# Keys summed over normalised tokens, one batch routed from its residual, and an output tail in halves, in a block of linear attention and experts

## What was changed

The value product per token is gone. The keys, with the decay in them, are summed against the normalised tokens and a column of ones; the 128 x 128 sums are turned, scaled with the modulation and multiplied with the value weights, once per batch, and the shift of the modulation comes in by a bias for the values. The key's relu moves from ScalarE to VectorE, and the key bias is split in three bf16 parts instead of two of fp32r. The router of batch 1 multiplies the turned residual with gate weights that have scale and mean taken in, and applies the reciprocal deviation and a shift to the logits; its normalised rows are made later and all by GpSimd. The first transfers are cut in smaller pieces, two of them issued by ScalarE. The modulation of groups 2 and 3 stands behind the first gelus, so that a gelu follows the exponents. The orders on TensorE, ScalarE and VectorE are new, the scatter of unit 25 becomes one of unit 23, and the last two groups are gated, turned, added and sent out in halves.

```diff
-SCATTERED = (0, 3, 4, 7, 10, 11, 14, 17, 18, 21, 24, 25, 27)
-
-
-WARM = 3
+SCATTERED = (0, 3, 4, 7, 10, 11, 14, 17, 18, 21, 23, 24, 27)
...
-            sp.dma_start(early_sb[:, :], early).then_inc(early_in, 16)
-            sp.dma_start(bk_sb[:, :], bk_row).then_inc(bk_in, 16)
+            sp.dma_start(const_sb[:, 0:P], const[:, 0:P]).then_inc(ident_in, 16)
+            sp.dma_start(early_sb[:, wmod_at:mod_b_at], early[:, wmod_at:mod_b_at]).then_inc(mod_a_in, 16)
+            sp.dma_start(early_sb[:, mod_b_at:], early[:, mod_b_at:]).then_inc(mod_b_in, 16)
             sp.dma_start(group(x_sb, 1), group(x_v, 1)).then_inc(x_in[1], 16)
-            sp.dma_start(const_sb[:, :], const).then_inc(const_in, 16)
-            sp.dma_start(attn_sb[:, :], attn).then_inc(attn_in, 16)
-            for g in range(2, GROUPS):
-                sp.dma_start(group(x_sb, g), group(x_v, g)).then_inc(x_in[g], 16)
+            sp.dma_start(attn_sb[:, D:3 * D], attn[:, D:3 * D]).then_inc(wkv_in, 16)
+            sp.dma_start(attn_sb[:, 0:D], attn[:, 0:D]).then_inc(wq_in, 16)
+            sp.dma_start(group(x_sb, 2), group(x_v, 2)).then_inc(x_in[2], 16)
+            sp.dma_start(const_sb[:, P:], const[:, P:]).then_inc(const_in, 16)
+            sp.dma_start(group(x_sb, 3), group(x_v, 3)).then_inc(x_in[3], 16)
+            sp.dma_start(attn_sb[:, 3 * D:], attn[:, 3 * D:]).then_inc(attn_in, 16)
...
+            for g in RESIDUALS:
+                rows = slice((g % GPB) * GN, (g % GPB + 1) * GN)
+                sp.wait_ge(x1_done, residuals_until(g))
+                sp.dma_start(base_rows[g // GPB][rows, :].rearrange("(t p) d -> p t d", p=P), group(xg, g)).then_inc(base_out, 16)
...
+            for b in range(B):
+                pool.tensor_scalar(wv_shift[:, b, :], col(attn_sb, ATTN, "wv"), modulation(MOD_SA, b), 0.0,
+                                   op0=ALU.mult, op1=ALU.add).then_inc(shift_wv_done, 1)
...
+            act.dma_start(early_sb[:, 0:wmod_at], early[:, 0:wmod_at]).then_inc(early_in, 16)
+            act.dma_start(bk_sb[:, :], bk_row).then_inc(bk_in, 16)
...
-            def key(g):
-                act.wait_ge(k_mm, g + 1)
-                if g >= 2:
-                    act.wait_ge(kv_mm, g - 1)
-                act.activation(k_sb[:, g % 2, :, :], tiled(k_ps), ACT.Relu).then_inc(k_done, 1)
+            def sums_of_keys(b):
+
+                act.wait_ge(sums_mm, (b + 1) * GPB)
+                act.activation(key_sums[:, b, :], key_sums_ps, ACT.Copy).then_inc(key_sums_done, 1)
+
+            def scaled_sums(b):
+                act.wait_ge(key_sumsT_mm, b + 1)
+                act.activation(key_sumsT[:, b, :], key_sumsT_ps, ACT.Copy, scale=scale_a[:, b:b + 1]).then_inc(key_sumsT_done, 1)
...
+            def turned_x1(g):
+                act.wait_ge(x1T_mm, g - GPB + 1)
+                act.activation(group(x1T, g - GPB), tiled(y_ps[g]), ACT.Copy).then_inc(x1T_done, 1)
...
-            normalise_b(2)
-            norm_std(GROUPS + 3)
-            modulated_b(2)
-            modulated_b(GROUPS - 1)
-
-            for b in range(B):
-                act.wait_ge(shift_done, (b + 1) * GPB)
-                at = slice(b * TPB, (b + 1) * TPB)
-                act.activation(expd[:, at, :], shifted[:, at, :], ACT.Exp).then_inc(expd_done, 1)
+            exponents(1)
+            exponents(0)
...
+                    if (c, f) == (0, FT - 1):
+                        modulated_b(2)
+                    elif (c, f) == (1, 0):
+                        modulated_b(3)
...
+            def gate_half(g, h):
+                act.activation(half(moeT, g, h), tiled(acc[g][:, h * GN // 2:(h + 1) * GN // 2]), ACT.Copy,
+                               scale=gate_col(1, g // GPB)).then_inc(moe_act, 1)
...
+                dve.scalar_tensor_tensor(k_sb[:, g % 2, :, :], tiled(k_ps), 0.0, dec_g.to_broadcast([P, GT, D]),
+                                         op0=ALU.max, op1=ALU.mult).then_inc(k_done, 1)
...
+            dve.tensor_tensor(v_bias[:, :, :], tiled(v_shift_ps), col(attn_sb, ATTN, "bv").unsqueeze(1).to_broadcast([P, B, D]),
+                              op=ALU.add).then_inc(v_bias_done, 1)
...
+                key_sum = key_sums[:, b, D:D + 1]
+                dve.wait_ge(key_sums_done, b + 1)
+                dve.wait_ge(v_bias_done, 1)
+                dve.wait_ge(kv_mm, b + 1)
+                dve.scalar_tensor_tensor(kv_full[:, b, :], v_bias[:, b, :], key_sum, kv_ps, op0=ALU.mult, op1=ALU.add)\
+                    .then_inc(kvfull_done, 1)
+                dve.tensor_scalar_mul(kv_heads[:, b, D:D + H], heads, key_sum).then_inc(kv_done, 1)
                 dve.wait_ge(kvfull_done, b + 1)
                 dve.tensor_tensor(kv_heads[:, b, 0:D], kv_full[:, b, :], blocks, op=ALU.mult).then_inc(kv_done, 1)
-
-            def value(g):
-
-                if g >= 2:
-                    dve.wait_ge(kv_mm, g - 1)
-                dec_g = dec[:, (g % GPB) * GT:(g % GPB + 1) * GT].unsqueeze(2)
-                dve.tensor_copy(v_sb[:, g % 2, :, D:D + 1], dec_g).then_inc(v_done, 1)
-                dve.wait_ge(v_mm, g + 1)
-                dve.tensor_tensor(v_sb[:, g % 2, :, 0:D], tiled(v_ps), dec_g.to_broadcast([P, GT, D]),
-                                  op=ALU.mult).then_inc(v_done, 1)
...
+                    logits = raw_logits[:, g, :, :]
+                    dve.tensor_tensor(raw_logits[:, g - GPB, :, :], tiled(y_ps[g][:, 0:GT * E], E),
+                                      rstd[:, (GROUPS + g) * GT:(GROUPS + g + 1) * GT].unsqueeze(2).to_broadcast([P, GT, E]),
+                                      op=ALU.mult).then_inc(raw_steps, 1)
+                    dve.wait_ge(raw_steps, 2 * (g - GPB) + 1)
+                    dve.tensor_tensor(logits, raw_logits[:, g - GPB, :, :], gate_shift[:, :].unsqueeze(1).to_broadcast([P, GT, E]),
+                                      op=ALU.add).then_inc(raw_steps, 1)
...
+            dve.scalar_tensor_tensor(gate_raw[:, :], gate_sums_ps[:, 0:E], -1.0 / D, gate_mod[:, 0, :], op0=ALU.mult, op1=ALU.add)\
+                .then_inc(gated_done, 1)
+            dve.tensor_copy(gate_shift[:, :], gate_sums_ps[:, E:2 * E]).then_inc(gated_done, 1)
...
+            def finish_half(g, h):
+                dve.wait_ge(moeT_mm, GPB + 2 * (g - GPB) + h + 1)
+                dve.tensor_tensor(half(x_sb, g, h), half(base_sb, g, h), tiled(turned_ps[g][h][:, 0:GN // 2]), op=ALU.add).then_inc(y_done, 1)
...
-            def value(g):
-                if g:
-                    pe.wait_ge(v_done, 2 * g)
-                for t in range(GT):
-                    last = pe.matmul(v_ps[:, t * D:(t + 1) * D], hT[:, g * GT + t, :], col(attn_sb, ATTN, "wv"),
-                                     start=True, stop=True)
-                last.then_inc(v_mm, 1)
-
-            def sum_kv(g):
+            def sum_keys(g):
 
                 pe.wait_ge(k_done, g + 1)
-                pe.wait_ge(v_done, 2 * g + 2)
+                if g == 0:
+                    pe.wait_ge(ones_col, 1)
                 if g == GPB:
-                    pe.wait_ge(q_done, GROUPS)
+                    pe.wait_ge(key_sums_done, 1)
                 for t in range(GT):
                     n = (g % GPB) * GT + t
-                    last = pe.matmul(kv_ps[g // GPB][:, 0:D + 1], k_sb[:, g % 2, t, :], v_sb[:, g % 2, t, :],
-                                     start=n == 0, stop=n == TPB - 1)
-                last.then_inc(kv_mm, 1)
-
-            pe.wait_ge(const_in, 16)
-            def keep_busy(bank, n, columns=GN):
-
-                for _ in range(n):
-                    pe.matmul(bank[:, 0:columns], ones[:, 0:P], ones[:, 0:columns], start=True, stop=True)
-
-            transposes(0)
-            keep_busy(warm_ps, 1)
-            pe.wait_ge(attn_in, 16)
-            query(0)
-            transposes(1)
-            pe.wait_ge(bk_steps, 4)
-            key(0)
-            pe.wait_ge(hT_done, 1)
-            transposes(2)
-            value(0)
+                    last = pe.matmul(key_sums_ps, k_sb[:, g % 2, t, :], xhat[:, g * GT + t, :], start=n == 0, stop=n == TPB - 1)
+                last.then_inc(sums_mm, 1)
+
+            def turn_sums(b):
+                pe.wait_ge(key_sums_done, b + 1)
+                if b == 0:
+                    pe.wait_ge(mod_steps, MOD_B)
+                else:
+                    pe.wait_ge(kvfull_done, b)
+                pe.transpose(key_sumsT_ps, key_sums[:, b, 0:D], ident).then_inc(key_sumsT_mm, 1)
+
+            def values_of(b):
+
+                pe.wait_ge(key_sumsT_done, b + 1)
+                pe.matmul(kv_ps, key_sumsT[:, b, :], col(attn_sb, ATTN, "wv"), start=True, stop=True).then_inc(kv_mm, 1)
...
+            def turn_x1(g):
+                pe.wait_ge(x1_done, residuals_until(g))
+                for t in range(GT):
+                    last = pe.transpose(y_ps[g][:, t * P:(t + 1) * P], xg[:, g * GT + t, :], ident)
+                last.then_inc(x1T_mm, 1)
+
+            def route_x1(g):
```

(148 more changed lines are left out.)

356 lines of the change are left out of this document (213 added, 143 removed).

## What the kernel has to compute

```python
mod = (silu(c) @ wmod).reshape(2, 6, 1, -1)             # sa, ca, ga, sb, cb, gb; ga, gb kept >= 0.25 in size
h = layernorm(x) * (1 + ca) + sa
q, k, v = h @ W_q.T + b_q, h @ W_k.T + b_k, h @ W_v.T + b_v   # 16 heads of 8
qf, kf = relu(q) * dec, relu(k) * dec                   # dec = exp(-n / N)
KV, Ksum = einsum('bhnd,bhne->bhde', kf, v), kf.sum(axis=2)
out = einsum('bhnd,bhde->bhne', qf, KV) / (einsum('bhnd,bhd->bhn', qf, Ksum) + 1e-6)
x = x + ga * (out @ W_o.T + b_o)
h = layernorm(x) * (1 + cb) + sb
scores = softmax(h @ gate_w.T)                          # 16 experts
topk_w, topk_idx = top_k(scores.T, 128)                 # in each batch, for each expert
y = sum over experts of topk_w * ((gelu(x_tok @ Wg.T) * (x_tok @ Wu.T)) @ Wd.T), added at topk_idx
x = x + gb * (y + shared expert(h))
```

## Where the time went without the edit

| | |
|---|---|
| measured time, median of 3 (lowest, highest) | 159.59 us (158.14, 161.25) |
| time of the profiled execution | 157.98 us |
| its span | 156.2 us |
| TensorE busy | 146.2 us, 94% |
| VectorE busy | 103.3 us, 66% |
| ScalarE busy | 72.1 us, 46% |
| GpSimd busy | 82.8 us, 53% |
| TensorE's share of the chain that ended last | 65% |

### One profiled run, no edit

How to read it: one execution, slowest core, us unless ns; L and a number is a source line. 1 busy time by engine, 2 the same in 40 slices (tenths; PEclk the granted TensorE clock), 3 DMA queues, 4 the chain that set the end, 5 groups by cost and what they waited for, 6 DMA issues and landing times.

```text
span 156.2 us, 2749 instructions
## 1 busy us (share of the span) xinstructions
PE 146.2 (94%) x912; PEld 111.1 (71%) x912; DVE 103.3 (66%) x351; ACT 72.1 (46%) x167; POOL 82.8 (53%) x87
## 2 busy tenths in 40 slices
PE   6999999999798999999999999999999999999990
PEld 3547987998474544444438999989998989888860
DVE  2698555789856999999855727455572745275772
ACT  3447332143769767100385545455554545345410
POOL 0264094020331777700377878787878787785500
PEclk9999999999999999999999999999999999999999
DMA  4999000024181300010022465664655657434667
GB/s 158 317 389 393 24 4 0 0 67 139 45 253 38 36 2 0 0 21 0 16 64 56 140 131 151 140 166 76 202 84 164 129 127 165 134 59 47 140 181 222
DMA packets 18753, 17.49 MB, mean 112 GB/s; under 512 B 3490, under 2 KB 15524, under 8 KB 18740
## 3 DMA queue, kind: packets, MB, share of 16 engines
q1 hardware_dynamic: 15812, 14.04, 29.2%
q0 software_dynamic: 2928, 3.29, 12.9%
HBM read 13.19 MB, written 4.13 MB: 111 GB/s over the span
## 4 chain that ended last, share of the span: by engine, by line
PE 65%; DVE 9%; DMA 7%; issue 6%; POOL 6%; ACT 5%; SPq 1%; POOLq 0%; DVEq 0%; ACTq 0%
PE psum L1250 14%; PE psum L1095 7%; PE psum L1263 7%; PE psum L1274 7%; PE psum L1099 4%; PE psum L1004 3%; POOL xe L437 3%; POOL base_rows L447 2%; PE psum L996 2%; DMA base_rows<-weighed,chosen_row 2%; PE psum L1024 2%; PE psum L1012 2%; PE psum L1032 2%; DMA early_sb<-in_early 2%; DMA xhat<-base_rows 2%
## 5 line engine op out<-in xcount | busy, mean ns | idle before, releaser
L437 POOL DMA_INDIRECT xe<-xhat_rows,chosen_row x32 | 32.6, 1018 | 19.6 <-DVE chosen_row L879 10.2
L1250 PE MATMUL psum<-xeT,wring 128*128 128x128 f32 x256 | 33.8, 276 | 0.0
L1250 PEld LDWEIGHTS psum<-xeT,wring 128*128 128x128 f32 x256 | 31.2, 192 | 1.3
L919 DVE TENSOR_TENSOR hid_e<-gelu_e,psum 128x256 f32<-128x256 f32 x32 | 13.4, 420 | 26.7 <-ACT gelu_e L584 26.2
L447 POOL DMA_INDIRECT base_rows<-weighed,chosen_row x13 | 23.0, 1769 | 5.7 <-issue 2.7
L579 ACT ACTIVATE xeT<-psum,mod,scale_b 128x128 f32<-128x128 f32 x32 | 14.6, 455 | 16.9 <-PE psum L1244 16.9
L1263 PE MATMUL psum<-wring,hid_e 128*128 128x128 f32 x128 | 20.6, 284 | 0.0
L584 ACT ACTIVATE gelu_e<-psum 128x256 f32<-128x256 f32 x32 | 12.3, 384 | 13.5 <-PE psum L1250 13.5
L1263 PEld LDWEIGHTS psum<-wring,hid_e 128*128 128x128 f32 x128 | 16.8, 191 | 1.5 <-DVE hid_e L919 0.6
L1274 PE MATMUL psum<-back,eo_hi 128*128 128x512 f32 x38 | 16.6, 436 | 0.0
L1274 PE MATMUL psum<-back,eo_lo 128*128 128x512 f32 x38 | 15.0, 394 | 0.0
(11 more groups left out here) (163 smaller groups left out, 255.6 us busy)
## 6 DMA issues: line engine op xcount, KB each, us to landing
wring<-in_wexp SPq DMA_DIRECT2D x16, 384.0 KB, 3.2
x_sb<-in_x SPq DMA_DIRECT2D x4, 256.0 KB, 4.5
base_rows<-xg SPq DMA_DIRECT2D x4, 256.0 KB, 2.8
xhat_rows<-xhat SPq DMA_DIRECT2D x4, 256.0 KB, 2.4
xhat<-base_rows SPq DMA_DIRECT2D x4, 256.0 KB, 3.1
out_y<-x_sb SPq DMA_DIRECT2D x4, 256.0 KB, 2.7
iota_sb<-in_iota SPq DMA_DIRECT2D x1, 512.0 KB, 7.0
xe<-xhat_rows,chosen_row POOLq DMA_INDIRECT x32, 3.0
```

The source lines that it names most:

```text
L437: pool.indirect_dma_start(out=xe[:, i % XSLOTS, :], out_offset=None, in_=xhat_rows[b], in_offset=bass.IndirectOffsetOnAxis(ap=chosen_row[: ...
L919: dve.tensor_tensor(hid_e[:, i % GSLOTS, :, :], gelu_e[:, i % GSLOTS, :, :], tiled(gu_ps[i % 2][:, F:2 * F]), op=ALU.mult).then_inc(hid_do ...
L1250: last = pe.matmul(gu_ps[i % 2][:, j * P:(j + 1) * P], wring[:, w_slot(i), j * P:(j + 1) * P], xeT[:, i % GSLOTS, :], start=True, stop=True)
```

## Forecast, written ahead of the run

The prediction took the chain up to the first search, 50.80 us in (TensorE's fixed order, then VectorE and the last group), as the bound. Front 3.6 plus tail 0.6 gave 4.2 us off 159.59; likeliest 155.2 us, range 152.8 to 158.0.

## Measured

New time over old: 0.9575, so faster.

The changed kernel takes 0.9575 of the time of the kernel before, 95% interval 0.9497 to 0.9654: 4.25% faster. On the 159.59 us that the forecast started from this is 6.8 us off, where it said 4.4 us: 152.8 us, which is just the lower end of the forecast range (152.8 to 158.0).

The account below looks back on a forecast made before the run.

Parts of the forecast that it names:

- TensorE sheds 3.6 us of value products: Front, TensorE: four value products of 0.89 us removed, 3.6 us in all; with added work and waits, 2 us off.
- The added products 1.2 us, the detour of the key sums 0.7 us: Front: value shift, key sums, small products and gate sums add about 1.2 us; two ScalarE copies and one turn may cost 0.7 us.
- Batch 1's routing: 1.5 us: Front's end: last turn, from the residual, can begin at once instead of 3.4 us later; two VectorE steps added; 1.5 us off.
- The first normalised tile 0.8 us sooner: Start: the exponential need not wait for the large transfer landing at 4.57 us, so the first normalised tile comes 0.8 us sooner.
- TensorE's work beside the search stays equal: Behind the search's start: two groups of turns (0.64 us each) come in, one filler goes out; TensorE's work expected equal.
- The tail: 0.6 us: End: last sum waits for the base rows' reload behind the last scatter; unit 23 scattered, halves let output leave 0.6 us earlier.
- Idle gaps in the thinner front lower the clock, and it ends at 161 us: Strongest way to the other side: TensorE's idle gaps in the thinner front lower its granted clock, now full; ends at 161 us.

## Looking back

### Why the prediction was right in direction and short in size

The time fell by 4.25% (interval 3.5 to 5.0%), 6.8 us of 159.59 us; the forecast was 4.4 us, faster by over 2% with a chance of 0.66. What moved it was named, but most of its sizes were off, in both directions, and one part of the change had no term.

**Main cause.** Two cuts in the front of like size, which add. With the sixteen value products put back alone as unread work the first attention division starts 3.55 us later and the search for the best scores 2.97 us later (both kernels with three long products of ones at the start), and in the changed kernel itself, with the same products put back, undisturbed executions have spans of 153.1 to 154.4 us in place of 149.5 to 150.2 us. With batch 1 routed again from its normalised rows the search starts 3.81 us later (that includes some loss by the granted clock). With both it starts 7.12 us later, and the kernel takes 1.014 (1.0043 to 1.0238) of the time before the change. A third, smaller cut comes with them: the change starts with two long products of ones in place of three, which is worth 1.1 us at the first division and 1.7 us at the search. Against all three stands what the rest of the new front costs. The start of the search through the steps: 50.80 us before; 54.10 us in the new front with all three undone; 50.79 us with the value products out; 46.98 us with the new routing too; 45.29 us with two long products. That is 5.5 us in all.

**"TensorE sheds 3.6 us of value products": right in mechanism and size.** From 12 us to the first division TensorE is busy 13.21 of 13.30 us, so the products put back, 3.6 us by the durations of before, came out as 3.55 us there and as 3.0 to 3.3 us at the search. The forecast, 3.6 us less some 0.4 us for waits, is about that. It holds in the new order alone: in the kernel before, with some 2.7 us of value products taken out, the search started only 1.42 us sooner, and the measured time did not differ (ratio 0.9962, 0.9911 to 1.0014). The gain needs both the cut and the order behind it.

**"The added products 1.2 us, the detour of the key sums 0.7 us": undersized, as far as known.** With both cuts and the third long product undone, the new front is 3.3 us slower than the old one. The first division starts 0.83 us later than before (25.31 against 24.48 us) though value products are gone from ahead of it. How the 3.3 us divide between the added products, the detour, the order, the fallen clock and the way in which the two parts were put back, no run shows.

**The third long product: left out of the forecast.** It went from three to two and no term stood for it; the shorter row gives 1.1 us at the first division in executions with an undisturbed start, and loses more than that in those with a slow one (below).

**"Batch 1's routing: 1.5 us": undersized, by more than two.** It was reckoned as the moved turn minus new VectorE steps. What counted was VectorE's waiting: before, between its first division and the search, it stood 2.7 us in all for attention products, 2.5 us for the last logits and 1.1 us for the rest; after, neither of the first two remains. From the first division to the search it is 19.98 us in place of 26.3 us. With the old routing put back, waits of 2.27 and 1.06 us for the last logits returned. The residual turns need no deviation, so TensorE does them while VectorE makes the statistics, and the logits lie ready when the factors do. The page "Perfetto Trace Analysis" of the Trainium skill, section "Optimization Strategy", says that a kernel can have several regimes with different most-contended engines and may gain from interleaving them. The trace agrees: up to the first division TensorE is the busy one, behind it VectorE is (18.16 of 20.00 us), and with TensorE's turns laid beside VectorE's statistics VectorE's waits there fell from 6.3 us to 0.9 us.

**"The first normalised tile 0.8 us sooner": it was, and it gained nothing.** VectorE's first tile started at 5.66 in place of 6.65 us. But GpSimd's first tiles took 0.81 in place of 0.48 us each (medians), and ScalarE's fixed order put the deviation of group 1 ahead of the first modulation; that began at 9.14 us in place of 8.72 us. This step failed: the term was 0.4 us of loss.

**"TensorE's work beside the search stays equal": held.** From the search to the end of the last product it is 99.02 us in place of 99.98 us, and the difference is TensorE waiting for two late gathers near the end (its weight loads stood 1.4 us for them). These waits were in the one profiled execution of the kernel before and in no other profile: with unit 25 (one pair of expert and batch) scattered again in the changed kernel the stretch was 98.98 us, and in the kernel before with only its value products replaced it was 98.96 us. So that 1.0 us is not a gain of the change; why the gathers came late in that execution is open.

**"The tail: 0.6 us": undersized.** With the last groups handled whole again the stretch behind the last product is 5.39 us in place of 4.88 us: the halves are worth 0.5 us. With unit 25 scattered again the last scatter waits 2.50 us for the one before it and the reload delays the last sums: 0.6 us. The mechanism of the reload was named, but its time was not added to that of the halves. Together they are worth 0.9 to 1.1 us: from the search to the end of the span it is 103.9 us, and 104.8 us in the kernel before with only its value products replaced.

**"Idle gaps in the thinner front lower the clock, and it ends at 161 us": a real risk of another size.** In two of five executions TensorE's products took twice their usual time until about 16.4 us (0.85 us for 128x512 where 0.43 us is usual, the ratio of its levels of 1.2 and 2.4 GHz), and the time was 155.25 and 156.54 us in place of 151.3 to 152.0 us. What was thinned is the row of fillers at the start, two long products in place of three: with three, four of four executions took 152.29 to 152.73 us, and over the four kernels with the new front and three of them none of 22 executions was over 2.0 us above its kernel's fastest, against 6 of 17 over the four with two. "TensorE: Matmul & The Clock Gate" of the Trainium skill, Part 1, says that the number of slow products at the start differs from run to run of the same kernel; the executions here agree, two of five with the slow start. A fall of the granted clock later on, as the forecast had it, cost little: at a mean granted clock of 0.982 to 0.985 the changed kernel took 151.76 and 152.03 us, at 1.000 it took 151.27 us.

**The sum.** The forecast's terms give 4.2 us, thus 155.4 us; its likeliest case was put at 155.2 us without a term for the rest. The traces give: front 5.5 us, tail 0.9 us, and 0.6 us that is the late gathers of the one execution before, less what they hid of its reload: 7.0 us off a span of 156.2 us, 149.2 us; undisturbed spans were 149.5 to 150.2 us. Of the 5.5 us the two cuts less their costs are 3.8 us (7.1 - 3.3), where the forecast's terms give 2.8 us (2.0 + 1.5 - 0.7), and the third long product is 1.7 us, which had no term; the 0.8 us for the first tile did not come. That the forecast holds the measured time, at the very edge of its range, is in part luck: the routing was priced far too low, the costs beside the cuts too low as well, and the two errors offset.

### What to carry to other kernels

Price a cut on the engine that feeds the chain by what waits behind it: in the old order at most half of a shorter TensorE row came through, in an order that left VectorE almost no waits 3.0 to 3.3 of 3.6 us. Where a normalisation stands ahead of a linear product, applying its factors to the small output lets the turns and products run while the statistics are made. Weigh a shorter filler row at the start by all executions, not by the best: here it saves about 1 us in most and costs over 3 us in others. And before a gain is put down to a change, see whether a second profile of the old kernel, or of a near copy, has the wait that seems to be gone: 1.0 us here had not been won.

### What the runs showed of the hardware that was not expected

- The granted clock's column read 1.00 in the windows up to 16 us in which the products took twice their usual time; the durations of like products show a slow start, the column did not. In the middle of the kernel it did show a fall, to 0.50.
- One wait of TensorE of 2.19 us at 41 to 43 us, among short products, was followed by a granted clock of 0.50 from 44 to 60 us. That execution took 163.95 us, and one of the same kernel with a mean granted clock of 0.989 took 155.42 us; the longer one also had the slow start (first division at 29.51 in place of 25.31 us), so the 8 us are not the price of that wait alone.
- A wait is not needed for such a fall: in the changed kernel with three long products at the start the granted clock fell to 0.53 from 44 to 46 us after TensorE had been busy 9.78 of the 10 us before. With two long products (and the tail whole) the column stayed at 1.00 from 36 to 60 us.
- GpSimd's normalisation of a 128x128 tile took 0.45 us in the median for the residual in the kernel before and 0.79 us in the changed one, whose operation is a subtraction with the mean read at a stride of two and whose output rows are 129 elements apart. Which of the three does it was not tried.
